# Factorised-interaction tower: who issues the first tables, how they are cut, and where the constants are waited for

**Profiler page.** One profiled execution on the slowest core, in us unless ns is written; L12 is line 12 of the kernel. 1 busy time (PEld: TensorE's weight loads), 2 busy tenths in 40 slices (PEclk: granted clock), 3 DMA queues, 4 the chain that ended last, 5 costly groups with the idle time before them and its releaser, 6 DMA issues.

```text
span 248.8 us, 3030 instructions
## 1 busy us (share of the span) xinstructions
PE 240.4 (97%) x1242; PEld 83.1 (33%) x1242; DVE 172.4 (69%) x182; ACT 18.6 (7%) x31; POOL 105.5 (42%) x108
## 2 busy tenths in 40 slices
PE   7699999888989999999999999999999999999996
PEld 3223332333333333333333333333333333333341
DVE  2899348767767787778788688788778788850021
ACT  2400010000000010000001000000000000000111
POOL 4897777777777777777777300000000000000000
PEclk9999999999999999999999999999999999999999
DMA  2798311414141416741413212000000000000000
GB/s 54 186 269 239 121 26 28 111 30 111 26 111 29 111 26 196 250 110 26 114 27 110 42 63 82 2 3 0 0 3 0 0 0 3 0 0 0 3 0 0
DMA packets 7878, 15.62 MB, mean 63 GB/s; under 512 B 2750, under 2 KB 3006, under 8 KB 7737
## 3 DMA queue, kind: packets, MB, share of 16 engines
q1 hardware_dynamic: 4536, 12.02, 15.9%
q0 software_dynamic: 3328, 3.41, 7.4%
HBM read 15.42 MB, written 0.00 MB: 62 GB/s over the span
## 4 chain that ended last, share of the span: by engine, by line
PE 94%; DMA 3%; ACT 1%; SPq 0%; issue 0%
PE t_ps L363 48%; PE z_ps L323 24%; PE tr_ps L312 6%; PE t_ps L379 4%; PE tr_ps L301 3%; PE t_ps L409 3%; PE z_ps L312 3%; DMA const<-consts 3%; PE tr_ps L379 2%; ACT e_pair L227 1%; DMA idx<-ids 1%; PE z_ps L416 1%; PE tr_ps L383 0%; SPq L184 0%; PE z_ps L301 0%
## 5 line engine op out<-in xcount | busy, mean ns | idle before, releaser
L283 DVE TENSOR_TENSOR prod<-t_ps,e_pair 128x1024 f32<-128x1024 f32 x128 | 148.7, 1218 | 46.0 <-PE t_ps L363 45.2
L363 PE MATMUL t_ps<-e_pair,k_sb 64*128 64x512 f32 x512 | 122.3, 608 | 2.8 <-ACT e_pair L227 2.7
L211 POOL DMA_INDIRECT rows<-table,idx x104 | 105.3, 1012 | 33.9 <-issue 31.4
L363 PEld LDWEIGHTS t_ps<-e_pair,k_sb 64*128 64x128 f32 x512 | 44.9, 186 | 73.5 <-DVE prod L283 38.4
L323 PE MATMUL z_ps<-prod,const 128*32 128x512 f32 x512 | 61.8, 599 | 0.0
L323 PEld LDWEIGHTS z_ps<-prod,const 128*32 128x32 f32 x512 | 13.3, 109 | 42.4 <-issue 23.4
L260 DVE TENSOR_SCALAR onehot<-prod,row_numbers 125x512 f32<-125x512 f32 x48 | 20.0, 489 | 3.3 <-ACT prod L220 3.2
L227 ACT COPY e_pair<-tr_ps 128x512 f32<-128x512 f32 x14 | 8.2, 585 | 138.3 <-PE tr_ps L301 121.7
L312 PE MATMUL tr_ps<-onehot,table 125*64 125x512 f32 x64 | 16.1, 663 | 2.1 <-DMA const<-consts 2.1
L289 DVE TENSOR_SCALAR rows<-t_ps,b_sb 128x512 f32<-128x512 f32 x2 | 1.5, 750 | 15.3 <-PE t_ps L379 15.3
L379 PE MATMUL t_ps<-z_sb,w_sb 128*128 128x512 f32 x24 | 10.9, 597 | 0.0
(11 more groups left out here) (27 smaller groups left out, 25.5 us busy)
## 6 DMA issues: line engine op xcount, KB each, us to landing
k_sb<-kernel_t SPq DMA_DIRECT2D x16, 512.0 KB, 3.9
rows<-table,idx POOLq DMA_INDIRECT x104, 2.5
table<-table SPq DMA_DIRECT2D x6, 250.0 KB
w_sb<-w SPq DMA_DIRECT2D x1, 1024.0 KB
w_sb<-w SPq DMA_DIRECT2D x1, 512.0 KB
dense_sb<-dense_t SPq DMA_DIRECT2D x1, 256.0 KB
const<-consts SPq DMA_DIRECT2D x1, 95.0 KB, 6.7
wd_sb<-wd SPq DMA_DIRECT2D x1, 64.0 KB
```

What stands on the lines that cost most here:

```text
L211: nc.gpsimd.indirect_dma_start(out=rows[:, i // 2, t, EMBED * (i % 2):EMBED * (i % 2 + 1)], out_offset=None, in_=tables[f], in_offset=bass ...
L283: nc.vector.tensor_tensor(prod[:, c % P_RING].rearrange("p (n b) -> p n b", n=2), t_ps[:, c % T_RING], meets, ALU.mult).then_inc(prod_done, 1)
L363: last = nc.tensor.matmul(t_ps[:, k % T_RING, bank, :], k_sb[half, k % (K_RING * K_GROUP), :], e_pair[half, pair, :], start=True, stop=True)
```

**Starting point.**

| what | value |
|---|---|
| median of 3 runs | 250.71 us (250.35 to 255.49) |
| profiled execution, its own time | 250.65 us |
| its span in the profile | 248.8 us |
| TensorE products busy | 240.4 us (97%) |
| VectorE busy | 172.4 us (69%) |
| GpSimd busy | 105.5 us (42%) |
| ScalarE busy | 18.6 us (7%) |
| chain that ended last | TensorE 94%, transfers 3%, ScalarE 1% |
| constants: issued, landed | 3.42 us, 10.10 us |

**Reference program.**

```
e = stack([tbl_f[ids[:, f]] for f in range(32)], axis=1)
row, col = triu_indices(32, k=1)
z = einsum('bni,oni,bno->bn', e[:, row], kernel, e[:, col])
h = concatenate([z, dense_ctx], axis=1)
h = maximum(h @ W_top1 + b_top1, 0)      # 512 wide
h = maximum(h @ W_top2 + b_top2, 0)      # 256 wide
y = h @ W_top3
```

**Modification.** The first two tables are issued by ScalarE at the start of its program, ahead of its copies and without waiting for the gather ids; the other four stay with SyncE behind that wait. Each table is moved as two transfers, of 112 and of 13 partitions. The wait for the constants moves from ahead of all look-ups to the first transpose. One idle product is run in place of two.

```diff
+TABLE_PARTS = (slice(0, 112), slice(112, TABLE_P))
 OH_RING = 2 * ROW_CHUNKS
-WARM = 2
+WARM = 1
...
+        def load_table(engine, j):
+            rows_of = tables[ONEHOT_FIELDS[j]].rearrange("(p k) e -> p k e", p=TABLE_P)
+            for part in TABLE_PARTS:
+                engine.dma_start(table[part, j], rows_of[part]).then_inc(table_arrived[j // 2], 16)
...
             sp.wait_ge(ids_arrived, 16)
-            for j, f in enumerate(ONEHOT_FIELDS):
-                sp.dma_start(table[:, j], tables[f].rearrange("(p k) e -> p k e", p=TABLE_P)).then_inc(
-                    table_arrived[j // 2], 16)
-                if j == 1:
+            for j in range(2, ONEHOTS):
+                load_table(sp, j)
+                if j == 3:
                     sp.dma_start(const[:], consts).then_inc(const_arrived, 16)
...
         @block.scalar
         def _(act):
+            for j in range(2):
+                load_table(act, j)
             for j in range(ONEHOTS):
                 act.wait_ge(ids_spread, j + 1)
...
             def transpose(q):
                 g = GATHERED_AT.index(q)
+                if g == 0:
+                    pe.wait_ge(const_arrived, 16)
                 pe.wait_ge(rows_arrived[g], 2 * 16 * NB)
...
-                pe.wait_ge(table_arrived[i], 2 * 16)
+                pe.wait_ge(table_arrived[i], 4 * 16)
...
-            pe.wait_ge(const_arrived, 16)
             for k in range(-1, NC):
```

**Effect.** Slower: a run takes 1.7% more time than it did.

With the change the kernel takes 254.90 us (median of 4 runs, 254.49 to 255.37) against 250.84 us before: a ratio of 1.0169, 95% interval 1.0141 to 1.0197. It is 1.7% slower; 247.4 us and a faster kernel were forecast.

What follows compares the result with a forecast made beforehand. The prediction took TensorE, last to be ready in the opening, to bound the kernel. It took 3.5 us off for the earlier look-ups and added 0.2 us: 250.7 - 3.5 + 0.2 = 247.4 us, range 245.3 to 250.2.

Steps and rivals of the forecast that it cites:

- The constants leave the path: Opening, TensorE: look-ups don't read the constants, so the 2.06 us idle before the first look-up goes.
- The first two tables, expected by 6 to 7.5 us: Opening transfers: issued near 1 us instead of 2.74 us, the two tables land by 6 to 7.5 us.
- The first look-up at about 6.9 us: Opening, TensorE: first look-up at about 6.9 us instead of 10.14 us, 3.2 us off the start.
- the spreading products' inputs to be ready at 3.94 us: Opening, TensorE: inputs ready at 3.94 us, so with one idle product the products start at about 3.97 us, not 5.17.
- TensorE's half pace in the opening lasts as long after the first look-up as before: Look-ups, TensorE: speeds up as long after the first look-up as today, saving 3.2 us.
- The sum: Whole kernel: 250.7 - 3.5 + 0.2 = 247.4 us.
- the one in which TensorE speeds up at once: Look-ups, TensorE: full pace at once, 24 chunks of 0.86 us from 6.9 us ending at 27.6 us; saves 5.4 us.
- The gathers aren't sped up, and about 0.3 us may be given back at a later transpose: GpSimd's gathers and TensorE's later transposes: gathers not sped up, about 0.3 us possibly lost; 0.2 us in the sum.
- VectorE's comparisons keep ahead of TensorE: Opening, VectorE: one-hot chunks cost 0.80 us each, so they keep ahead of TensorE's chunks of 0.86 us.
- The way to a slower kernel that I named: Opening: early tables delay ids and gathers, TensorE stays longer at half pace; about 252 us; slower by over 2% 0.03.

Runs made afterwards that it cites:

- one pause in the row: The kernel after with the 17th comparison held until TensorE has used six chunks, for one gap in VectorE's row; 249.6 us (one run).

**Why the prediction was wrong.**

**The main cause.** The kernel became 4 us slower because one of GpSimd's gathers took 16.72 us instead of 0.94 us, shut out while VectorE compared float32 ids in SBUF without a pause, and TensorE then waited for gathers. Before, the longest gather took 5.63 us and no transpose waited for gathers. With the ring of one-hot tiles cut from 16 to 6, which forces pauses on VectorE, the longest gather was 1.28 us and the kernel took 248.89 us instead of 254.90. With the kernel before left as it was, but its gathers held from the fifth on until the comparisons were over, it took 255.89 us. The first shows that the lockout is needed for the loss, the second that late gathers are enough for it. With VectorE reading the ids from PSUM instead of SBUF, an equally unbroken row of 48 comparisons let every gather through at 0.94 us.

**How the change brought it on.** Before, TensorE began the look-ups so late (10.14 us, 2.97 us behind the first comparison) that VectorE filled all 16 one-hot tiles and had to wait for TensorE; in its trace the steps between comparisons stretch from 18 us on, and the 48 took 20.03 us. After, TensorE begins 1.03 us behind the first comparison, the tiles never run out, and the 48 take 19.09 us in steps of 0.396 us. Holding TensorE's first look-up back by 2.4 us in the kernel after brought the pauses back (the 48 took 20.07 us), the longest gather was 3.26 us, and the kernel took 251.43 us. So the earlier look-up is what brought the loss on. That it did so through the pauses is argued and not fully shown: both in the kernel before (17.02 us) and with the look-up held (14.26 us) the stuck gather came free before the first stretched step. Nor was the margin wide: in the kernel before with its gathers held, the first look-up began at 9.72 us instead of 10.14 us, and the row had no pause either (19.22 us). Which part of the change is needed for the earlier look-up, the early tables, their cut into two transfers or the later wait for the constants, was not run. In the kernel after the constants were issued at 5.27 us and took 3.3 us to land, so with their wait left in its old place the first look-up could have begun at 8.6 us by estimate, against 7.93 us. The one idle product less plays no part: with it put back the kernel took 255.05 us.

**What the loss consists of.** Two waits of TensorE for gathers, 1.29 and 2.44 us, and 2.9 us at a lowered clock behind the second: from the third to the fourth transposes 11.62 us against 8.74 us before, at a granted clock of 0.60 from 50 to 58 us. Of these 6.7 us, 2.9 us, over two fifths, are thus clock and not waiting. The 2.9 us gained up to the second pair's look-up stand against it: 1.3 + 2.5 + 2.9 - 2.9 is 3.8 us, and the span grew by 3.9 us.

**The steps, one by one.**
- The constants leave the path: right. The 2.06 us wait for them is gone. The first two tables, expected by 6 to 7.5 us, had landed by 5.1 us and held nothing back.
- The first look-up at about 6.9 us: 1 us too early, it came at 7.93 us. I had taken the spreading products' inputs to be ready at 3.94 us as before, and they were ready 0.9 us later: the conversion of the ids starts at 3.93 us instead of 2.83 us. In every kernel with the early table transfers the first gather, which waits for its ids, starts at 3.84 to 3.93 us; in both without them at 2.89 and 2.99 us. The early transfers cost the small ones about 1 us; that they share the engines is argued from these starts and was not measured apart.
- TensorE's half pace in the opening lasts as long after the first look-up as before, for a gain of 3.2 us: by the weight loads it lasted 3.1 us instead of 4.2 us. This gave back 0.7 us of that 1 us, and the look-ups ended 2.9 us earlier. The sum took 3.5 us, a value between this case and the one in which TensorE speeds up at once (5.4 us), worked out from neither.
- "The gathers aren't sped up, and about 0.3 us may be given back at a later transpose": this step failed. The sum held 0.2 us for it, and what the late gathers took back was 6.7 us. The step took the gathers' pace as given. The 5.63 us gather stood in the timeline I read, beside a row of comparisons of 19.24 us, and the prediction leaves it out. That VectorE's comparisons keep ahead of TensorE was right, and counted only as good: VectorE never waiting is what left GpSimd without a pause. It had to be asked what that gather waited for and whether the change takes this away or makes it longer. The gathers' slack was small: the 24th landed at 51.23 us after, and its transposes ran at 50.42 us before.
- The way to a slower kernel that I named, ids and gathers delayed by the early table transfers and a longer half pace of TensorE, has the right engine in it and the wrong mechanism: the half pace was shorter, and the delay was 0.85 us of the first gather, which the kernel with the smaller ring has too (3.93 us) while it is faster than before.

**With the Trainium skill.** The Trainium skill, page "SBUF — State Buffer", section "SBUF: two separate sides", says that VectorE and GpSimd share one pair of SBUF ports under an exclusive lock, and that GpSimd cannot write the descriptors of its transfers while VectorE runs an operation that takes both ports. The traces agree in the main: three stuck gathers ended 0.12 us after the row of comparisons did (26.11 against 25.99, 26.62 against 26.50, 29.47 against 29.35 us), where its section "A bandwidth-pool intuition that's wrong (but worth ruling out)" gives "blocked until DVE-end + ~115 ns". The Trainium skill, page "VectorE: DVE Perf Modes", section "Mode 2×_2P — use both read ports for one tensor", says that the mode that reads one tensor through both ports works from SBUF and cannot be had from PSUM, which has one read port. Here the comparison from SBUF came every 0.396 us and blocked, the one from PSUM every 0.658 us and let every gather through at 0.94 us. The traces show two things beside it: one gather stayed shut out over 41 comparisons, not only over the one under way when it started, and the lock is not held over a whole row, since most gathers slipped into an unbroken row at 1.28 us.

**What stays open.** What decides whether a gather slips through an unbroken row or is stuck for the rest of it. With one pause in the row, gathers that slipped through started 1.58 us apart, four steps of 0.396 us, and so each 0.11 to 0.12 us behind the start of a comparison; but the five stuck gathers of all traces started at the same place of a step, so this place does not decide it. And two stuck gathers came free inside an unbroken row (17.02 us in the kernel before, 14.26 us with the look-up held).

**What to carry to other kernels.**

Before speeding up one engine, look at what its slowness was giving to others: a wait of VectorE for free tiles may be what lets GpSimd's transfers through. A single long gather beside a dense row of float32 operations from SBUF to SBUF is a warning; break the row up (here a ring of 6 in place of 16, 6 us), or read from PSUM where VectorE has time to spare. And a wait of TensorE can cost more than its length: here 2.44 us of waiting were followed by 2.9 us of lost pace.

**What the runs showed of the hardware.**

- A gather beside a dense row of SBUF comparisons is slower even when it isn't stuck: of sixteen that ran wholly inside such a row, fifteen took 1.24 to 1.28 us and one 1.01 us, against 0.94 us undisturbed. Beside a row that reads from PSUM they took 0.94 us.
- A wait of 1.29 us left TensorE's granted clock at 1.00; behind one of 2.44 us it fell to its lower level, and so it did behind one of 2.37 us with the gathers held and one of 2.93 us with the second idle product put back.
- In the opening the granted clock reads 1.00 although products and weight loads run at half their later pace. The first short weight load came at 11.02 us in the kernel after, at 14.26 us with the second idle product put back and at 14.59 us with the one pause, with the first look-ups at 7.93, 8.44 and 8.10 us. In this opening the column can't be trusted; the weight loads' durations can.
